# Causal zeros and maxima splits on GpSimd, transposed inputs from the host, and a new timetable

## The edit

- In causal tasks the matmul that added causal_k to the second scores is gone. GpSimd writes zeros into the square of p_sb on the diagonal behind each exponential (96 selects, of 2 or 4 heads by 128 columns), and the product with the values waits for that. The row without keys uses causal_first in the first scores, and a floor of 1e-30 under its sum replaces the product with keep_row.
- The four operations that split the maxima go from VectorE to GpSimd.
- x, the context and the full mask also come transposed from the host: the transposes on TensorE of the causal inputs (4 per sequence) and of the masks (4 per sequence), with ScalarE's copies, are gone; a second integer mask is loaded and converted on GpSimd.
- The stacks are zeroed one by VectorE and two by ScalarE, and a stack's DMAs wait for the zeros alone, not for the rows of ones. The first loads have a new order, and each sequence has its own x_in, which also takes the result.
- In the last task, 18 matmuls with results that nothing reads are put between the dependent steps, and the second half of the up projection goes to another bank.
- The table AT is new for all tasks and engines; the order of the tasks is the same.

```diff
+        def up_bank(n, half):
+            return O_BANK if n == N - 1 and half == 1 else TAIL_BANK
...
-        SET = (5, 5, 4)
+        SET = (4, 4, 3)
 
         def constant_rows(eng, k):
 
-            for i, (what, is_) in enumerate(((stacks[k][:, :, :, :].bitcast(f32), 0.0),
-                                             (k_stack[k][96:ROWS_T].bitcast(f32), ONE_ONE),
+            eng.wait_ge(zeroed[k], 1)
+            for i, (what, is_) in enumerate(((k_stack[k][96:ROWS_T].bitcast(f32), ONE_ONE),
                                              (q_stack[k][0:1].bitcast(f32), ONE_ONE), (v_sb[k][:], 1.0),
                                              (max_part[k % 2][:, :, :, 24:TURN], 0.0))[0:SET[k]]):
                 if i:
                     eng.wait_ge(buffers_set[k], i)
...
-                if b >= 3:
-                    sp.wait_ge(*in_pe.upto(AT_TASK[CAUSAL, b - 3]))
-                if b >= 4:
-                    sp.wait_ge(*plus_pool.upto(AT_TASK[CAUSAL, b - 4]))
-                sp.dma_start(x_in[b % 4][:], tokens(x, b)).then_inc(x_loaded[b % 4], 16)
-                sp.dma_start(ctx_in[b % 3][:], tokens(ctx, b)).then_inc(ctx_loaded[b % 3], 16)
+                sp.dma_start(xc_t[b][:, 0, :], x_t[b, :, :]).then_inc(t_loaded[b], 16)
+                sp.dma_start(xc_t[b][:, 1, :], ctx_t[b, :, :]).then_inc(t_loaded[b], 16)
+                sp.dma_start(x_in[b][:], tokens(x, b)).then_inc(x_loaded[b], 16)
...
-                        sp.wait_ge(buffers_set[k], SET[k])
+                        sp.wait_ge(zeroed[k], 1)
...
+            sp.dma_start(xc_t[0][:, 0, :], x_t[0, :, :]).then_inc(t_loaded[0], 16)
+            sp.dma_start(w4_sb[:, 0:2, :], w4_view[:, 0:2, :]).then_inc(weights0, 16)
+            sp.dma_start(xc_t[0][:, 1, :], ctx_t[0, :, :]).then_inc(t_loaded[0], 16)
+            sp.dma_start(col[:], bias_col).then_inc(col_loaded, 16)
+            sp.dma_start(w4_sb[:, 2:4, :], w4_view[:, 2:4, :]).then_inc(weights1, 16)
+            sp.dma_start(row[:, 0:3, :], row_view[:, 0:3, :]).then_inc(row_loaded, 16)
             sp.dma_start(x_in[0][:], tokens(x, 0)).then_inc(x_loaded[0], 16)
-            sp.dma_start(ctx_in[0][:], tokens(ctx, 0)).then_inc(ctx_loaded[0], 16)
-            sp.dma_start(w4_sb[:, 0:4, :], w4_view[:, 0:4, :]).then_inc(weights0, 16)
-            sp.dma_start(col[:], bias_col).then_inc(col_loaded, 16)
-            sp.dma_start(row[:, 0:3, :], row_view[:, 0:3, :]).then_inc(row_loaded, 16)
...
-            def prep_mask(n):
-
-                bank_free("TAIL")
-                pe.wait_ge(*mask_dve.upto(n))
-                for kt in range(TILES):
-                    for qt in range(TILES):
-                        mm = nc.tensor.transpose(
-                            TAIL_BANK[:, :].bitcast(bf16)[:, kt * TOKENS + qt * P:kt * TOKENS + (qt + 1) * P],
-                            sm_q[BATCH[n] % 2][:, qt, kt * P:(kt + 1) * P], ident_b[:])
-                mm.then_inc(mask_pe.sem, 1)
-                free_after["TAIL"] = mask_act.upto(n)
...
-                                     ident_b[:], causal_q[:, :].rearrange("p (a k) -> p a k", a=1)
-                                     .broadcast_to([P, heads_in, P]), start=True, stop=False, skip_group_check=True)
+                                     ident_b[:], (causal_q if qt else causal_first)[:, :]
+                                     .rearrange("p (a k) -> p a k", a=1).broadcast_to([P, heads_in, P]), start=True, stop=False, skip_group_check=True)
...
-                if l == CAUSAL:
-                    nc.tensor.matmul(dst[:, :].rearrange("p (h q) -> p h q", h=heads_in)[:, :, 0:P],
-                                     ident_b[:], causal_k[:, :].rearrange("p (a k) -> p a k", a=1)
-                                     .broadcast_to([P, heads_in, P]), start=True, stop=False, skip_group_check=True)
                 for e in range(heads_in):
                     mm = nc.tensor.matmul(dst[:, e * qs:(e + 1) * qs],
                                           k_stack[n % 3][0:ROWS_T, h0 + e, kt * P:(kt + 1) * P],
                                           q_stack[n % 3][0:ROWS_T, h0 + e, q0:TOKENS],
-                                          start=(l == CROSS), stop=(l == CROSS or e == heads_in - 1),
-                                          skip_group_check=(l == CAUSAL))
+                                          start=(l != SELF), stop=(l != SELF or e == heads_in - 1))
                 mm.then_inc(t_pe.sem, 1)
 
...
-                pe.wait_ge(*t_act.upto(n, (g + 1) * UNITS[n] // 2 - 1))
+                weights = zero_pool if LAYER[n] == CAUSAL else t_act
+                pe.wait_ge(*weights.upto(n, (g + 1) * UNITS[n] // 2 - 1))
...
+                if n == N - 1:
+                    pe.wait_ge(*s_dve.upto(n))
+                    keep_streaming(13)
...
+                if n == N - 1:
+                    keep_streaming(2)
...
+                if n == N - 1:
+                    keep_streaming(3 * half)
+
+            def keep_streaming(times):
+
+                for _ in range(times):
+                    nc.tensor.matmul(S_BANK[0][:, :], ident_b[:],
+                                     causal_q[:, :].rearrange("p (a k) -> p a k", a=1).broadcast_to([P, 4, P]),
+                                     start=True, stop=True)
 
...
+            def zero_stacks(k):
+
+                nc.scalar.activation(stacks[k][:, :, :, :].bitcast(f32).rearrange("p h c t -> p (h c) t"),
+                                     ident_f[:, :].rearrange("p (a t) -> p a t", a=1).broadcast_to([P, 2 * HEADS, P]),
+                                     ACT.Copy, scale=0.0).then_inc(zeroed[k], 1)
...
+            act.wait_ge(ident_made, 1)
+            zero_stacks(1)
...
+            def split_max(n, g):
+
+                src = neg_max[n % 2][:, :, 8 * g:8 * g + 8]
+                rest = max_rest[n % 2][:, :, 8 * g:8 * g + 8]
+                part = max_part[n % 2][:, g, :, 0:24].rearrange("p t (c h) -> p t c h", c=3)
+                if n < 2 and g == 0:
+                    pool.wait_ge(buffers_set[n], SET[n])
+                if n >= 2:
+                    pool.wait_ge(*turn_pe.upto(n - 2, g))
+                pool.wait_ge(*s_dve.upto(n, (g + 1) * UNITS[n] // 2 - 1))
+                nc.gpsimd.tensor_copy(part[:, :, 0, :], src).then_inc(split_pool.sem, 1)
+                pool.wait_ge(*split_pool.upto(n, 4 * g))
+                nc.gpsimd.tensor_tensor(rest, src, part[:, :, 0, :], ALU.subtract).then_inc(split_pool.sem, 1)
+                pool.wait_ge(*split_pool.upto(n, 4 * g + 1))
+                nc.gpsimd.tensor_copy(part[:, :, 1, :], rest).then_inc(split_pool.sem, 1)
+                pool.wait_ge(*split_pool.upto(n, 4 * g + 2))
+                nc.gpsimd.tensor_tensor(part[:, :, 2, :], rest, part[:, :, 1, :], ALU.subtract)\
+                    .then_inc(split_pool.sem, 1)
+
+            def causal_zeros(n, u):
+
+                pool.wait_ge(*t_act.upto(n, u))
+                kt, h0, heads_in = unit_of(CAUSAL, u)
+                kt = 1 - kt
+                block = p_sb[:, kt, h0:h0 + heads_in, kt * P:(kt + 1) * P]
+                nc.gpsimd.affine_select(out=block, in_=block, compare_op=ALU.is_gt, fill=0.0, base=0,
+                                        pattern=[[0, heads_in], [1, P]], channel_multiplier=-1)\
+                    .then_inc(zero_pool.sem, 1)
+
...
+            def mask_turned(n):
+
+                b = BATCH[n]
+                if b >= 2:
+                    pool.wait_ge(*t_pe.upto(AT_TASK[SELF, b - 2]))
+                pool.wait_ge(smt_loaded, 16 * (b + 1))
+                nc.gpsimd.tensor_scalar(sm_k[b % 2][:].rearrange("p t q -> p (t q)"),
+                                        smt_int[:].rearrange("p t q -> p (t q)"), 0.0, -BIG,
+                                        ALU.is_equal, ALU.mult).then_inc(mask_pool.sem, 1)
+
+            pool.wait_ge(made, 6)
+            pool.wait_ge(consts_made, 3)
+            constant_rows(nc.gpsimd, 0)
             row_waited = False
...
+                guard = GUARD * (LAYER[n] == CAUSAL)
+                first = 2 + guard if qt else 0
                 dve.wait_ge(*o_pe.upto(n, qt))
                 sums = bass.AP(OUT_BANK, DK, [[512, P], [32, PAIRS], [256 + VW, 2]])
                 vals = bass.AP(OUT_BANK, 0, [[512, P], [32, PAIRS], [256 + VW, 2], [1, DK]])
+                if qt == 0 and guard:
+                    nc.vector.tensor_scalar(rsum[:, 0, :, :], sums, TINY, None, ALU.max).then_inc(o_dve.sem, 1)
+                    dve.wait_ge(*o_dve.upto(n, 0))
+                    sums = rsum[:, 0, :, :]
+                    first += 1
```

More of the change, by code:

```diff
@@ L21 @@
 EPS = 1e-5
+TINY = 1e-30
 BIG = float(2 ** 100)
@@ L52 @@
 FFNS = [l in FFN for l in LAYER]
+FFN_TASKS = [n for n in range(N) if FFNS[n]]
 FFN_NO = [sum(FFNS[:n]) for n in range(N)]
 AT = [
[6 rows of a table removed]
-     "add": 55, "pv0": 56, "stats": 56, "centre": 57, "norm": 58, "t_add": 68, "t_stats": 70, "pv1": 71,
```

(140 more changed lines are left out.)

184 lines of the change are left out of this document (80 added, 104 removed), and 331 rows, old and new, of the table AT.

## The computation

```python
scores = jnp.einsum('bhqd,bhkd->bhqk', q, k) / jnp.sqrt(jnp.float32(D_K))
allowed = j < i + mask                       # mask == 0
scores = jnp.where(allowed, scores, NEG_INF)
attn = jax.nn.softmax(scores, axis=-1)
attn = attn.at[:, :, 0, :].set(0.0)
ctx = jnp.einsum('bhqk,bhkd->bhqd', attn, v)
...
x = layer_norm(query + attn_out, ln1_g, ln1_b)
ffn = jax.nn.relu(x @ W1 + b1) @ W2 + b2
out = layer_norm(x + ffn, ln2_g, ln2_b)
# then: self-attention under a mask, layer norm; cross-attention, layer norm; feed-forward, layer norm
```

## Where the time went without the edit

| | us |
|---|---|
| median of 3 runs | 565.66 (564.23 to 567.48) |
| the profiled execution, its own time | 567.62 |
| its span in the trace | 565.9 |
| TensorE matmuls busy in the span | 508.9 (90%) |
| VectorE busy | 407.4 (72%) |
| ScalarE busy | 313.1 (55%) |
| GpSimd busy | 126.4 (22%) |

### Its profile

How to read it: one execution, slowest core, us unless ns; L and a number is a source line. 1 busy time by engine, 2 the same in 40 slices (tenths; PEclk the granted TensorE clock), 3 DMA queues, 4 the chain that set the end, 5 groups by cost and what they waited for, 6 DMA issues and landing times.

```text
span 565.9 us, 10727 instructions
## 1 busy us (share of the span) xinstructions
PE 508.9 (90%) x3888; PEld 339.5 (60%) x3888; DVE 407.4 (72%) x1093; ACT 313.1 (55%) x633; POOL 126.4 (22%) x195
## 2 busy tenths in 40 slices
PE   3476999999999999999999999999999988999854
PEld 1343757767766776675766567565666655665433
DVE  6158557798677888578788887788697879786431
ACT  1121575565556465655666656675566676576711
POOL 8541022131033021211230310222020232112110
PEclk9998799999999999999999999999999999999986
DMA  4977055323025236145244233334234234500000
GB/s 127 131 155 138 3 70 83 44 33 44 2 31 75 31 49 83 22 42 63 49 44 49 48 40 46 45 38 59 31 40 58 40 45 47 57 11 12 12 9 10
DMA packets 48612, 28.51 MB, mean 50 GB/s; under 512 B 2200, under 2 KB 48176, under 8 KB 48560
## 3 DMA queue, kind: packets, MB, share of 16 engines
q1 hardware_dynamic: 48560, 27.82, 34.8%
HBM read 7.22 MB, written 1.05 MB: 15 GB/s over the span
## 4 chain that ended last, share of the span: by engine, by line
PE 63%; DMA 18%; DVE 6%; ACT 4%; SPq 3%; POOL 3%; issue 2%; POOLq 0%; ACTq 0%; DVEq 0%
DMA stacks<-qk_part 13%; PE bank L679 9%; PE bank L740 9%; PE bank L723 9%; PE bank L791 6%; PE bank L805 5%; PE bank L715 4%; DMA stacks<-max_rows 4%; PE bank L671 4%; PE bank L627 3%; SPq L533 3%; PE bank L754 3%; PE bank L675 2%; ACT p_sb L910 2%; DVE neg_max L976 2%
## 5 line engine op out<-in xcount | busy, mean ns | idle before, releaser
L976 DVE TENSOR_REDUCE neg_max<-bank 128x2 f32<-128x512 f32 (+1 forms) x352 | 232.3, 683 | 52.8 <-PE bank L679 51.9
L910 ACT ACTIVATE p_sb<-bank 128x512 f32<-128x512 f32 x352 | 204.1, 597 | 77.5 <-PE bank L723 72.6
L679 PE MATMUL bank<-stacks 96*128 96x256 bf16 (+1 forms) x768 | 137.5, 268 | 2.1 <-DMA stacks<-qk_part 2.1
L723 PE MATMUL bank<-stacks 128*128 128x256 bf16 (+1 forms) x768 | 133.9, 265 | 5.8 <-ACT p_sb L910 4.0
L679 PEld LDWEIGHTS bank<-stacks 96*128 96x128 bf16 x768 | 73.0, 100 | 39.3 <-issue 7.5
L723 PEld LDWEIGHTS bank<-stacks 128*128 128x128 bf16 x768 | 69.2, 98 | 41.3 <-ACT p_sb L910 10.4
L740 PE MATMUL bank<-p_sb,v_sb 128*32 128x512 f32 (+1 forms) x768 | 85.5, 562 | 2.8 <-ACT p_sb L910 2.3
L917 ACT ACTIVATE ot_sb<-bank 128x512 f32<-128x512 f32 x48 | 28.7, 597 | 71.0 <-PE bank L740 71.0
L671 PE MATMUL bank<-sm_q,ident_b 128*128 128x512 bf16 x128 | 48.6, 380 | 1.3 <-DMA stacks<-qk_part 1.3
L715 PE MATMUL bank<-sm_k,ident_b 128*128 128x512 bf16 x128 | 48.7, 380 | 0.5 <-ACT p_sb L910 0.3
L740 PEld LDWEIGHTS bank<-p_sb,v_sb 128*32 128x32 f32 x768 | 21.3, 109 | 40.1 <-issue 39.1
(11 more groups left out here) (96 smaller groups left out, 636.6 us busy)
## 6 DMA issues: line engine op xcount, KB each, us to landing
stacks<-qk_part SPq DMA_DIRECT2D x144, 128.0 KB
sm_int<-self_mask SPq DMA_DIRECT2D x8, 256.0 KB, 6.5
w_sb<-w SPq DMA_DIRECT2D x3, 512.0 KB, 7.8
x_in<-x SPq DMA_DIRECT2D x8, 128.0 KB, 4.3
ctx_in<-ctx SPq DMA_DIRECT2D x8, 128.0 KB, 4.5
out<-result SPq DMA_DIRECT2D x8, 128.0 KB, 1.8
row<-bias_row SPq DMA_DIRECT2D x1, 960.0 KB, 14.1
stacks<-max_rows SPq DMA_DIRECT2D x48, 12.0 KB
```

The lines of the kernel that those rows point to most:

```text
L679: mm = nc.tensor.matmul(dst[:, e * keys:(e + 1) * keys], q_stack[n % 3][0:ROWS_S, h0 + e, qt * P:(qt + 1) * P], k_stack[n % 3][0:ROWS_S, h ...
L723: mm = nc.tensor.matmul(dst[:, e * qs:(e + 1) * qs], k_stack[n % 3][0:ROWS_T, h0 + e, kt * P:(kt + 1) * P], q_stack[n % 3][0:ROWS_T, h0 + ...
L910: nc.scalar.activation(p_sb[:, kt, h0:h0 + heads_in, q0:TOKENS], t_bank(n, u)[:, :].rearrange("p (h q) -> p h q", h=heads_in), ACT.Exp, sc ...
L976: nc.vector.tensor_reduce(neg_max[n % 2][:, qt, h0:h0 + heads_in], s_bank(n, u)[:, :].rearrange("p (h k) -> p h k", h=heads_in), axis=AX.X ...
```

## On the chip

Faster: a run takes 4.1% less time than it did.

| | before | after |
|---|---|---|
| median, us | 566.57 (564.23 to 568.33, 4 runs) | 542.90 (540.33 to 545.52, 4 runs) |
| span of the profiled execution | 565.9 | 543.8 |
| TensorE busy, matmuls | 508.9, 3888 | 485.2, 3746 |
| VectorE, ScalarE, GpSimd busy | 407.4, 313.1, 126.4 | 380.1, 308.9, 213.0 |
| mean granted clock | 0.978 | 0.984 |

The ratio is 0.9585, with a 95% interval of 0.9525 to 0.9645: 24 us faster. The forecast was 521 us (509 to 534), 45 us faster.

A forecast was written before the change was run, and what follows sets the result against it. The prediction took TensorE to bound the kernel between its start and last task. From 565.7 us it took 40 (TensorE's work), 5 (start) and 3 (end) and added 3 (waits): 520.7, so 521 us, range 509 to 534.

The forecast's parts named there:

- The step that failed: On TensorE: removing causal_k matmuls (30.6 us), input transposes and mask transposes frees 42 us, of which 40 were counted.
- TensorE is busy for 98% of the middle, so only its work counts: From 200 to 300 us: TensorE busy 98.46 us, so time taken off it should leave the span nearly whole.
- VectorE's relief: Between start and last task: time moved from VectorE to GpSimd should be worth little by itself; VectorE busy 79.81 us.
- The start: At the start: zeros spread over engines, inputs already turned and a smaller first weight load take off 5 us.
- The end: In the last task: filling matmuls keep the clock high, and with the up projection give back about 3 us.
- The rival of the forecast: Causal tasks: GpSimd's selects at 3 us each, or slowing VectorE, make TensorE wait, some 575 us; slower by any way 0.04.
- The 3 us charged for waits in the new table: Whole kernel: the new table mixes work differently, so 3 us were added for waits it was not free of.
- the weaker rival: Products with the values: GpSimd holds single ones back, half the gain is lost, 540 us; no chance of its own given.

The follow-up runs named there:

- run 337: Not a run label: "had run 337 matmuls by 80 us" is a verb and a count of matmuls.
- the kernel with the new table alone: The changed kernel with causal_k matmuls and 64 transposes back on TensorE, splits back on VectorE, unread matmuls out: 556.92 us, ratio 0.9826 to the kernel before.
- three parts undone: The changed kernel with the causal_k matmuls and 64 transposes put back and the 18 unread matmuls taken out: 551.78 us, ratio 0.9731 to the kernel before.

## Afterwards

### Why the prediction was right or wrong

The direction was right (542.9 us after 566.6 us, ratio 0.9585), the size was not: 45 us were forecast, 24 us came, and 542.9 us lies outside the range of 509 to 534 us.

**The main cause of the gain, as measured, is not the work taken off TensorE.** Three parts make it up, none of them above half. Undone one after the other from the changed kernel, by medians: the causal_k matmuls, transposes and unread matmuls together 8.9 us (542.9 to 551.8), the splits of the maxima off VectorE 5.1 us (to 556.9), and the new table with the new layouts, first fills and the second bank 10.2 us (to 567.1). They add up to 24.2 us. The largest is the last one; in its trace 7.8 us lie behind the last exponential. The pieces inside it were not run apart.

**The step that failed: 40 us for the work taken off TensorE.** It added recorded durations (30.6 us for causal_k, 11.4 us for the transposes). Neighbouring matmuls overlap in the record: one of 256 columns lasts 0.27 us and the next starts after 0.11 us. With the 96 causal_k matmuls put back alone, TensorE was busy for 9.3 us more and the kernel took 551.0 us, 8.1 us more; with as many transposes put back alone it was 3.7 us busier and took 546.4 us, 3.5 us more, a difference that the runs hardly resolve. So the term measured 11.6 us in these two runs, and 8.9 us with both put back and the unread matmuls out: it was mis-sized by three to four and a half times.

**Starts against starts would still have been too high.** For causal_k the distances from start to start say 64 x 0.11 + 32 x 0.22 = 14 us; 8.1 us came in the changed kernel, and 4.8 us when the same matmuls were taken out of the kernel before. That fits a fixed table, made for other durations, which can't use all the time that it is given, and gaps of TensorE that take up added work. No run tested this reason.

**"TensorE is busy for 98% of the middle, so only its work counts" failed too.** With TensorE's work unchanged, moving the splits off VectorE gained 5.1 us. The kernel that keeps TensorE's 3888 matmuls and VectorE's splits, with the new table, took 556.9 us, 10.2 us under the kernel before, but of the 10.8 us between the traces of the two only 2.9 lie ahead of the end of the last exponential. From 80 to 150 us it ran 621 matmuls in 68.7 busy us, the kernel before 593 in 67.2: 4.7% more matmuls, though not of quite the same mix, for 2.3% more busy time. A matmul counts as busy until its end, past the start of the next, and that can hide short stalls.

**VectorE's relief was forecast as worth little; putting the splits back cost 5 to 7 us.** With the splits back on VectorE alone the kernel took 549.7 us, 6.8 us more. VectorE's share (79.81 of 100 us in the middle) was read as room, but TensorE's next scores wait for a maximum: its weight loads waited 11.9 us for maxima with the splits in front, 3.1 us without. In the kernel before, with the splits on VectorE at other places in the table, they waited 5.4 us. So the relief in the change itself may be worth less than 5 us, and the table's part more than 10; the two were not told apart.

**The start: 5 us were forecast, about nothing came.** With TensorE's work the same and the splits on VectorE, the new start had run 337 matmuls by 80 us, the old one 341. In the changed kernel the last fill of a stack on the chain of waits ended at 20.8 us instead of 29.4 us, but then GpSimd waited 6.8 us for the load of the key mask. With the key mask's bias moved out of the way of the first splits, a gap of 6.7 us on TensorE closed, GpSimd's next sum waited for the bias rows until 36.0 us, and the kernel took 545.0 us, no faster.

**The end: 3 us were forecast, through matmuls that keep the clock up; 7.8 us came, and about 4 of them through the clock.** The last products ran at the clock 0.50 before, the lower of its two levels, and at 1.00 in the kernel with the new table alone, which has no unread matmuls. Their rows at the two clocks differ by 4.0 us. Of the rest, 0.9 us are a wait between the halves of the last up projection that the second bank removes, and 2.9 us come from the order: the products of the task before fill the gaps of the last task instead of standing ahead of it. So the size of the clock's part was about right and its cause was not the filling: without the 18 unread matmuls the kernel took 544.7 us, no real difference, and its clock stayed at 1.00. The unread matmuls themselves lengthened the chain behind the last exponential from 21.4 to 23.4 us.

**The rival of the forecast fell.** GpSimd's selects took 411 and 638 ns, not several us, VectorE's maxima took 683 ns with and without them, and leaving out all 96 made no difference that the runs resolve (542.4 us). The 3 us charged for waits in the new table had the wrong sign. That the weaker rival named 540 us was chance: its cause, GpSimd holding the products back, is not what happened.

### What to carry to other kernels

Price a matmul that goes or comes by the distance from its start to the next start, and where TensorE's busy time is a union of overlapping records, take a further discount: here 29.8 us of rows were 9.3 us of busy time and 8.1 us of kernel. Compare how full TensorE is by how many matmuls of known shapes a window holds, not by its busy share alone, and look at the last task by itself: what happened there was worth nearly as much as all the work taken off TensorE. An engine at 70% can still be in the way where the bottleneck waits for one of its results, and the place of a side chain in its queue matters as much as the engine that it is on.

### What the runs showed that was not expected

Neither the unread matmuls nor their absence decided the clock in the end. The table has what the profiled execution of each kernel shows for the last up projection, the same 8 matmuls in each (in the kernel before, 4 and 4):

| kernel | unread matmuls | last up projection, us |
|---|---|---|
| changed | yes | 1.98 |
| key mask's bias later | yes | 3.54 |
| without selects | yes | 3.45 |
| causal_k matmuls back | yes | 1.97 |
| transposes back | yes | 1.98 |
| splits back on VectorE | yes | 1.98 |
| without unread matmuls | no | 1.98 |
| three parts undone | no | 3.58 |
| only the table left | no | 1.98 |

In the kernel before, the clock fell to 0.70 and then 0.50:

```profile
546.00:550.00 4.00, 0.51 (x3) 0.29 (x2) 2.85 (x11) 0.00 (x0) 1.44 (x3) 0.70 0.11 33
550.00:554.00 4.00, 2.51 (x6) 1.46 (x6) 0.00 (x0) 1.22 (x3) 0.17 (x1) 0.50 0.00 0
```

What made the difference among the kernels with the new table was not found; the fall costs about 1.5 us of an execution.

With the key mask's wait gone, the clock was 0.67 from 40 to 50 us, against 0.91 in the changed kernel, with DMAs as busy in both. But five other kernels that keep that wait had 0.73, 0.75, 0.76, 0.81 and 0.87 there, so it isn't shown that the wait has to do with it.
